# V as the stationary operand of the attention's second product, Wo ahead of the mixing by W2, four gathers of key rows issued early, and 34 matmuls on ones

**Profile.** The page is one execution under the profiler, slowest core; times in us unless marked ns, Lnnn a source line. Parts: engine busy times, 40 slices in busy tenths (PEclk is TensorE's granted clock), DMA queues, the critical chain, the costliest instruction groups (busy, mean ns, idle before and its releaser), DMA issues.

```text
span 193.0 us, 5683 instructions
## 1 busy us (share of the span) xinstructions
PE 121.3 (63%) x2462; PEld 101.1 (52%) x2462; DVE 85.6 (44%) x321; ACT 61.2 (32%) x160; POOL 60.7 (31%) x65
## 2 busy tenths in 40 slices
PE   7690099996560000002111588979999999899894
PEld 7580089884450000001000276958898888888763
DVE  4850547899930000000000167996575565656020
ACT  2230126559631000002000045846163472624110
POOL 4877300005787777777775000000000000000000
PEclk9969559999955555555555555558999999999999
DMA  6762830150144142351311000000000000000001
GB/s 198 234 217 67 216 120 14 57 167 4 35 129 116 45 144 54 102 143 46 124 36 39 0 0 3 5 3 3 20 14 31 7 31 25 11 31 3 31 16 42
DMA packets 10200, 12.47 MB, mean 65 GB/s; under 512 B 3400, under 2 KB 7890, under 8 KB 10176
## 3 DMA queue, kind: packets, MB, share of 16 engines
q0 software_dynamic: 3456, 6.74, 12.2%
q1 hardware_dynamic: 6432, 4.82, 8.0%
q10 hardware_dynamic: 288, 0.56, 0.9%
HBM read 13.38 MB, written 2.38 MB: 82 GB/s over the span
## 4 chain that ended last, share of the span: by engine, by line
PE 50%; issue 27%; ACT 7%; another core or an unknown queue 7%; DVE 3%; DMA 3%; POOL 1%; ACTq 0%
PE pp L883 10%; PE pp L865 8%; PE pp L749 8%; PE pp L911 5%; PE pp L929 3%; PE pp L898 3%; PE pp L921 3%; PE pp L743 2%; PE pp L822 2%; ACT pr L400 2%; PE pp L834 2%; PE pp L935 2%; DMA ii<-ints 2%; PE pp L852 1%
## 5 line engine op out<-in xcount | busy, mean ns | idle before, releaser
L258 POOL DMA_INDIRECT kvw<-kv_tok,oidx x40 | 40.1, 1003 | 35.7 <-DVE oidx L620 23.8
L865 PE MATMUL pp<-KT,qT 32*32 32x160 f32 x512 | 17.3, 361 | 50.6 <-issue 48.4
L651 DVE CUSTOM_DVE_ANT_0 sm<-pp,mask 128x160 f32<-128x160 f32 x64 | 16.4, 320 | 64.4 <-remote 55.4
L865 PEld LDWEIGHTS pp<-KT,qT 32*32 32x32 f32 x512 | 10.1, 119 | 56.6 <-issue 53.5
L400 ACT ACTIVATE pr<-sm,mn 128x160 f32<-128x160 f32 x64 | 22.4, 419 | 28.6 <-DVE mn L651 28.6
L883 PE MATMUL pp<-kvw,PT 32*64 32x33 f32 x1280 | 24.2, 228 | 0.6 <-issue 0.5
L749 PE MATMUL pp<-wqkv_sb,x0T 128*128 128x128 f32 (+1 forms) x96 | 18.4, 338 | 9.5 <-ACT x0T L296 9.2
L883 PEld LDWEIGHTS pp<-kvw,PT 32*64 32x64 f32 x1280 | 22.2, 144 | 3.2 <-issue 1.6
L749 PEld LDWEIGHTS pp<-wqkv_sb,x0T 128*128 128x128 f32 x96 | 15.5, 210 | 11.5 <-ACT x0T L296 9.6
L296 ACT ACTIVATE KT<-pp 128x640 f32<-128x640 f32 x8 | 5.5, 693 | 31.5 <-remote 30.3
L661 DVE STREAM_TRANSPOSE PT<-pr 128x640 f32<-128x640 f32 x16 | 13.3, 838 | 5.0 <-ACT pr L400 4.9
(11 more groups left out here) (159 smaller groups left out, 182.7 us busy)
## 6 DMA issues: line engine op xcount, KB each, us to landing
xs<-x SPq DMA_DIRECT2D x2, 512.0 KB
out<-sq SPq DMA_DIRECT2D x8, 128.0 KB, 1.8
kvw<-kv_tok,oidx POOLq DMA_INDIRECT x40
kv_tok<-kvn SPq DMA_DIRECT2D x2, 264.0 KB, 3.4
wqkv_sb<-wqkv ACTq DMA_DIRECT2D x1, 512.0 KB, 3.6
kv_tok<-kvn SPq DMA_DIRECT2D x2, 256.0 KB, 3.4
w_sb<-w SPq DMA_DIRECT2D x1, 384.0 KB
cst<-consts SPq DMA_DIRECT2D x1, 286.5 KB
```

What stands on the lines that cost most here:

```text
L258: pool.indirect_dma_start(out=dst, out_offset=None, in_=src, in_offset=bass.IndirectOffsetOnAxis(ap=idx, axis=0), **kw).then_inc(s, 16)
L651: v.tensor_tensor_reduce(out=sm[:, h, :], in0=ps[h // HPG][:, WQ * (h % HPG):WQ * (h % HPG) + WQ], in1=mask[:, n, :], scale=1.0, scalar=FA ...
L865: last = mm(ps[g][cols, WQ * a:WQ * a + WQ], qT[rows, n, a, cols], KT[rows, n % 2, b, :], start=True, stop=True, tile_position=(32 * g, 32 ...
```

**Old kernel.**

| | before |
|---|---|
| median of three executions | 195.77 us (194.25 to 200.06) |
| profiled execution, its own time | 194.98 us |
| span of the profile | 193.0 us |
| mean granted TensorE clock | 0.761 of full |
| TensorE matmul busy | 121.3 us in 2462 records |
| VectorE, ScalarE, GpSimd busy | 85.6, 61.2, 60.7 us |

**Task.**

```python
x = x + mix(x, W0[subject])                     # einsum bct,bcd->bdt: mixes the 32 tokens of a sequence
q, k, v = x @ Wq.T, x @ Wk.T, x @ Wv.T          # heads of 32; q and k: RMS norm, scale, rotary embedding
k_blocks, v_blocks = write(k, v, at=pos)        # pos = kv_len + t, into blocks of 16 rows
k_all, v_all = k_blocks[table], v_blocks[table] # 257 blocks of a sequence, gathered
p = softmax(where(in_window, q @ k_all.T / 16, -inf))
x = x + (p @ v_all) @ Wo.T
x = x + mix(x, W2[condition])                   # the same einsum with other weights
x = x + x @ W3.T + scale * (x @ A[adapter].T) @ Bm[adapter].T
```

**Patch.** In `pv`, V (32 x 32) becomes the stationary operand and PT (64 columns) the moving one, on all sixteen 32 x 32 tiles of the array; a second product with ones as the stationary operand gives the softmax sums. V rows lose their column of ones. The output comes transposed, so `wo_rows` applies Wo straight after the normalisation, x0 is added (`z_added`), and one mixing by I + W2 (`mixed`) follows; `x0_mixed`, `o_mixed`, `x2_out` and the second block-diagonal copy of W2 go. Four quads are issued before the first overlay, the gather of W2 after two of them, and its way through device memory after the stores of k and v. The rotary embedding of q goes in four units of two tiles. `keep_busy`, matmuls of 128 x 128 ones, runs in four places: 10, 12, 6 and 6 times.

```diff
-ROW = VAT + G * E_
+ROW = VAT + G * HD
@@ gpsimd
-            gather(w2r[:, :], w2, I("condb")[0:B], S["w2g"])
...
-            load_quads(0)
+            for i in range(2):
+                load_quads(i)
+            gather(w2r[:, :], w2, I("condb")[0:B], S["w2g"])
+            for i in range(2, HT):
+                load_quads(i)
...
-            load_quads(1)
...
-                if i < NT - 2:
-                    load_quads(i + 2)
+                if i < HT:
+                    load_quads(i + HT)
@@ vector
+                o, l = (pp[:, O_BANK:O_BANK + BPT, at:at + HPG * T].rearrange("p b (a t) -> p b a t", t=T)
+                        for at in (0, L_AT))
+                link(v.reciprocal(inv_l[:, :, :, :], l))
+                v.tensor_tensor(oT[:, :, :, :].rearrange("p a b t -> p b a t"), o, inv_l[:, :, :, :], ALU.mult)\
+                    .then_inc(S["on"], 1)
...
+                v.tensor_tensor(z_sb[:, :], ps[Z_BANK][:, M_AT:M_AT + D], x0k[:, n, :], ALU.add).then_inc(S["zs"], 1)
@@ tensor
-                        last = mm(ps[O_BANK + b % 2][half:half + 64, E_ * g:E_ * g + E_], PT[rows, n % 2, g, c, :],
-                                  kvw[rows, n, c, at:at + E_], start=(c == 0), stop=(c == NCH - 1),
-                                  tile_position=(32 * b, half))
...
+                for at in (L_AT, 0):
+                    for c in range(NCH):
+                        for b in range(BPT):
+                            for g in range(G):
+                                rows, out_rows_ = slice(32 * b, 32 * b + 32), slice(32 * g, 32 * g + 32)
+                                lhs = kvw[rows, n, c, VAT + HD * g:VAT + HD * g + HD] if at == 0 else ones[rows, 0:HD]
+                                last = mm(ps[O_BANK + b][out_rows_, at:at + HPG * T], lhs, PT[rows, n % 2, g, c, :],
+                                          start=(c == 0), stop=(c == NCH - 1), tile_position=(32 * b, 32 * g))
...
+                for a in range(HPG):
+                    last = mm(ps[Z_BANK][:, M_AT:M_AT + D], oT[:, a, :, :].rearrange("p b t -> p (b t)"), wo_sb[:, a, :],
+                              start=(a == 0), stop=(a == HPG - 1))
...
+                    last = mm(ps[X_BANK][:, M_AT + c * P:M_AT + (c + 1) * P], z_sb[:, c * P:(c + 1) * P], w2bd[:, n, :],
+                              start=True, stop=True)
...
+            pe.wait_ge(S["xke"], HT + 2)
+            keep_busy(Q_BANK, 10)
             keys(0)
-            pe.wait_ge(S["qte"], HT)
...
+            for n in range(NT + 2):
                 m = n - 2
                 if n < NT:
                     scores(n)
...
                 if m >= 0:
-                    o_mixed(m)
...
+                    adapters(m)
+                if 1 <= n <= NT:
+                    pv(n - 1)
+                    wo_rows(n - 1)
+                if m >= 0:
+                    y_out(m)
+                if n in (1, 3, 4):
+                    q_transposes(max(1, n - 1), Q_BANK)
+                if n < 3:
+                    keep_busy(X_BANK if n == 1 else Q_BANK, 12 if n == 0 else 6)
+                if n < NT - 1:
                     keys(n + 1)
+                if n == NT:
+                    mixed(n - 1)
                 if m >= 0:
...
                     y_done(m)
...
+                if 1 <= n < NT:
+                    mixed(n - 1)
```

More of the change, by code:

```diff
@@ L26 @@
 NSLOT = 11
-NX = 4
+NQ = 4
 TWW = 12
@@ L31 @@
 NU = NW * B
-E_ = HD + 1
 VAT = G * HD
-ROW = VAT + G * E_
+ROW = VAT + G * HD
 WQ = NCH * T
@@ L102, in program @@
         ts_ = sb("ts", [P, HT, D])
-        st = sb("st", [P, 4, 5, HT * H])
+        st = sb("st", [P, 2 + NQ, 5, HT * G])
         cosT = sb("cosT", [P, NT, 16])
@@ L154, in program @@
         PT = sb("PT", [P, 2, G, NCH, HPG * T])
-        rs = sb("rs", [P, H])
-        o_sb = sb("o_sb", [P, 2, 2, P])
-        om = sb("om", [P, 2, 2, HPG, T])
+        inv_l = sb("inv_l", [P, BPT, HPG, T])
+        oT = sb("oT", [P, HPG, BPT, T])
+        z_sb = sb("z_sb", [P, D])
         x2T = sq[:, 0:2, :].rearrange("p k (c s) -> p k c s", c=2)
@@ L163, in program @@
         ps = [pp[:, i, :] for i in range(8)]
[L164 to L169, removed]
+        O_BANK, Z_BANK, X_BANK, Y_BANK, Q_BANK = 4, 4, 5, 6, 7
+        K_AT, L_AT, M_AT, XA_AT = WQ * HPG, HPG * T, 128, 384
+        X0_BANKS = (6, 7, 4, 5)
+        names = ("ints consts fdata wqkv wo w3 ball msd i0 it tw dg qi bi bndg kvs w2g w2i w2s w2dl w2bd "
+                 "wr twr lw lk lke oi mask trig sin x0p x0s kp kve vp ve qp qe sqs ss rt cc rot xkp xke x2e "
+                 "w3i qtp qte ktp kte sp smn ex pt ob on zp zs x2p yap yae yp ye dch").split()
         S = {n: sem(n) for n in names}
@@ L190, in over, with unit_tiles @@
             return bass.AP(tensor=t.tensor, offset=t.offset + start, ap=[list(t.ap[0])] + [list(d) for d in dims])
-        def om_at(m, at, width):
-            return ps[OM_BANK if m in (0, NT - 1) else Y_BANK][:, OM_AT + at:OM_AT + at + width]
         def half_of(n):
             return slice(HT * n, HT * n + HT)
+        def unit_tiles(n):
+            return half_of(n) if n < 2 else slice(2 * (n - 2), 2 * (n - 2) + 2)
         def rope_operands(n):
-            nh, half, a = (G, n, 2) if n < 2 else (H, n - 2, 0)
-            tiles = half_of(half)
+            nh, a = (G, 2) if n < 2 else (H, 0)
+            tiles = unit_tiles(n)
+            count = tiles.stop - tiles.start
             at = D // 2 if n == 1 else 0
@@ L208, in table @@
                 return t[:, tiles, a:a + 2, :].rearrange("p i a d -> p i (a d)").unsqueeze(2)\
-                    .broadcast_to([P, HT, nh, HD])
+                    .broadcast_to([P, count, nh, HD])
             raw, rot = (heads(kvr[:, tiles, :]), heads(kvn[:, tiles, :])) if n < 2 else (heads(q[:, tiles, :]),) * 2
-            inv = st[:, n, 3, 0:nh * HT].rearrange("p (i h) -> p i h", h=nh).unsqueeze(3)\
-                .broadcast_to([P, HT, nh, HD])
+            inv = st[:, n, 3, 0:nh * count].rearrange("p (i h) -> p i h", h=nh).unsqueeze(3)\
+                .broadcast_to([P, count, nh, HD])
             if n < 2:
                 sqv = heads(sq, at)
-            elif n == 2:
-                sqv = over(pr[:, :, :, :, :], 0, (D, HT), (HD, H), (1, HD))
-            else:
-                sqv = over(sm[:, :, :], 0, (D, HT), (HD, H), (1, HD))
-            return raw, rot, heads(yn, at), heads(tc_, at), heads(ts_, at), table(CC), table(SS), inv, sqv
+            elif n < 4:
+                sqv = over(pr[:, :, :, :, :], 2 * D * (n - 2), (D, 2), (HD, H), (1, HD))
+            else:
+                sqv = over(sm[:, :, :], 2 * D * (n - 4), (D, 2), (HD, H), (1, HD))
+            y, tc, tsn = (heads(t[:, 0:count, :], at) for t in (yn, tc_, ts_))
+            return raw, rot, y, tc, tsn, table(CC), table(SS), inv, sqv
         @block.sync
@@ L248, in _ @@
                 sp.dma_start(tok_rows[:, half_of(half), 0:VAT], kvn[:, half_of(half), 0:VAT]).then_inc(S["kvs"], 16)
+            sp.wait_ge(S["w2i"], 1)
+            for h in range(HPG):
+                sp.dma_start(w2_b[h].rearrange("c m d -> m c d"),
+                             w2r[16 * h:16 * h + 16, :].rearrange("m (c d) -> m c d", c=T)).then_inc(S["w2s"], 16)
+            sp.wait_ge(S["w2s"], 16 * HPG)
+            for b in range(BPT):
+                sp.dma_start(w2d[32 * b:32 * b + 32, :, :], w2_b[b // HPG]).then_inc(S["w2dl"], 16)
             for m in range(NT):
@@ L340, in root @@
                 if n == 1:
-                    nc.scalar.activation(st[:, 0:2, 1, 0:G * HT], st[:, 0:2, 0, 0:G * HT], ACT.Sqrt)\
-                        .then_inc(S["rt"], 2)
+                    nc.scalar.activation(st[:, 0:2, 1, :], st[:, 0:2, 0, :], ACT.Sqrt).then_inc(S["rt"], 2)
+                elif n == 2:
+                    nc.scalar.activation(st[:, 2, 1, :], st[:, 2, 0, :], ACT.Sqrt).then_inc(S["rt"], 1)
                 else:
-                    nc.scalar.activation(st[:, n, 1, :], st[:, n, 0, :], ACT.Sqrt).then_inc(S["rt"], 1)
+                    nc.scalar.activation(st[:, 3:6, 1, :], st[:, 3:6, 0, :], ACT.Sqrt).then_inc(S["rt"], 3)
             x0T_out(0)
@@ L368, in x0_out, with qT_out @@
                 act.wait_ge(S["xkp"], i + 1)
-                acopy(x0k[:, i, :], ps[6 + i % 2][:, 0:256]).then_inc(S["xke"], 1)
+                acopy(x0k[:, i, :], ps[X0_BANKS[i % 4]][:, 0:256]).then_inc(S["xke"], 1)
+            def qT_out(c, bank):
+                act.wait_ge(S["qtp"], c + 1)
+                acopy(qT[:, 2 * c:2 * c + 2, :, :].rearrange("p i h t -> p (i h t)"), ps[bank][:, 0:512])\
+                    .then_inc(S["qte"], 1)
             for i in range(NT):
                 q_out(i)
[L373 to L377, removed]
+                if i in (1, 3, 5):
+                    squares(2 + i // 2)
             x0_out(0)
-            for i in range(1, NX):
+            root(2)
+            x0_out(1)
+            squares(5)
+            for i in range(2, NT):
                 x0_out(i)
```

(285 more changed lines are left out.)

33 lines of the change are left out of this document (6 added, 27 removed).

**Effect.**

| | before | after |
|---|---|---|
| median of ten executions | 195.44 us (194.25 to 202.66) | 260.47 us (257.64 to 263.21) |
| profiled execution | 194.98 us | 262.43 us |
| span of its profile | 193.0 us | 260.6 us |
| TensorE records | 2462 | 3746 |

The account below looks back on a forecast made before the run. It took an idle stretch until the gathers are through, then a nearly solid TensorE, to set the time. 2.0 us more a tile, 16 over eight, less 4.6, made some 11 us slower: 207 us, range 172 to 218.

Parts of the forecast that it names:

- The side: Whole kernel: slower, given a chance of 0.57, against 0.34 for faster and 0.09 for no change.
- The engines stand still again until the gathers are through: Compute engines, idle from about 57 to 110 us before: they idle again, since the change takes no gathers off.
- Two gathers out of their chain save 2 us: Chain of gathers: two of them leave it, saving about 2 us by the length of one.
- The mixing of x0 goes, 2.6 us less: Behind the stall: the mixing of x0 goes, 2 us and a little more in copies, counted as 2.6.
- PV at 12 ns a record, 3.9 us a tile: TensorE-bound tile loop: 320 records at an estimated 12 ns take 3.9 us instead of 2.6, 1.3 more a tile.
- The old spacing of 16 ns: PV in the tile loop: at this spacing 320 records take 5.2 us a tile, and the kernel about 217 us.
- TensorE waits 0.9 us for the normalisation: Between PV and Wo: TensorE waits for a reciprocal and a product, two VectorE operations of about 0.42 us.
- The clock: Matmuls on ones: they give some time back if the clock rises earlier; no size given.
- Wo costs 0.2 us less, and the matmuls on ones some us: Wo takes 0.87 us instead of 1.09; the matmuls on ones cost some us if the stall ends as before.
- The other side, 168 us with tiles worked on as they arrive: Gather stretch: if engines no longer stand still, most of the 50 us overlaps, about 168 us; faster had 0.34.

**Why the prediction was wrong.**

The changed kernel took 260.47 us where 195.44 were taken before, 1.334 times as long; 207 us had been predicted, in a range of 172 to 218. The side was right and the size was not.

**The main cause** is that the new PV has 320 records a tile instead of 160, and they come faster than TensorE gets its instructions. Within PV, after every 128 records (256 instructions, a weight load and a matmul each), TensorE stands for up to 2.3 us with no wait on another engine, while a 16 KB packet of instructions lands 1.2 to 1.6 us before it goes on, at every one of the pauses. With the product of ones, half of the records, left out, the kernel took 219.25 us, 41.2 less, and the standing fell from 22.0 us to 3.3, counted from 128 us on. By estimate, 1,280 records at 11.3 ns are another 14.5 us of the 41.2, and the rest probably goes with the clock. With that product kept and cut to one column of 64 it took 260.44 us: the columns are free, the instructions are not. The Trainium skill, "Runtime: NRT & Kernel Launch", section "Instruction fetch mechanics", says that instructions come in blocks of 256, 16 KB. The traces agree: ten packets more on the instruction queue for 2,568 instructions more. The Trainium skill also calls the cost of crossing a block mostly hidden. The kernel before agrees, with no wait of TensorE over 0.6 us in its loop; the changed one differs, with a pause of up to 2.3 us a block. Weight loads were not varied apart from their matmuls, but in the pauses no weight is loaded either.

Point by point:

- *The engines stand still again until the gathers are through.* Right: VectorE's first minimum came at 109.83 us, before at 110.25. What holds them for 50 us was not tried and stays open.
- *Two gathers out of their chain save 2 us.* They went, but the first overlay began at 47.22 us instead of 45.06, because its index was ready later, and the last gather ended at 104.50 instead of 104.65. Next to nothing was gained.
- *The mixing of x0 goes, 2.6 us less.* It went, but 24 records of matmuls on ones stood in its place on the chain for 5.30 us (from 110.95 us).
- *PV at 12 ns a record, 3.9 us a tile.* This is the term that failed. The array's rate was foreseen well, 11.3 ns within a burst, but PV took 7.3 us of a tile (155.19 to 162.50 us) against 2.6 before. The old spacing of 16 ns was read as a property of the records, and what else a record needs was not asked. The runs showed a supply of 128 records in no less than 3.45 us (157.86 to 161.31), 27 ns a record. A tile before had 266 records in 7.94 us, 128 in 3.8 us: it was already close to that limit, but nothing in its own trace waited for it.
- *TensorE waits 0.9 us for the normalisation.* It waited 2.3 us a tile. The reciprocal was priced like any VectorE operation on 128 x 256, 0.42 us, and took 1.77. Without it the kernel took 248.97 us, 11.5 less.
- *The clock.* The sum had no term for it in the loop. In each of the eight tiles the granted clock fell from 1.0 to 0.5 during or right behind the pauses in PV: Wo took 2.07 us, and 1.13 where no pause was left; W3 1.71 and 0.86. Leaving out the product of ones and the reciprocal together (199.46 us, 61.0 less) beats the two singly (41.2 and 11.5) by 8.3 us, most of it by this reading the clock's, which no run held fixed.
- *Wo costs 0.2 us less, and the matmuls on ones some us.* Wo's saving was lost to the clock. The 24 matmuls on ones inside the loop cost 4.6 us: without them the kernel took 255.84 us.
- *The other side, 168 us with tiles worked on as they arrive.* It did not come, since the standstill was the same.

With neither the product of ones nor the reciprocal the kernel is at 199.46 us, 4 us from the kernel before: these two, with the clock, are 61 of the 65 us. What makes up the last 4 was not looked for; the 24 matmuls on ones (4.6 us) or the three pauses left in PV (4.2 us) would each be enough, and which it is stays open.

**What to carry to other kernels.**

Packing small matmuls onto more tiles of the array makes each cheaper for the array and none cheaper to fetch: count a loop's TensorE instructions, weight loads included, and compare 256 of them with the time that the loop gives them (here 3.45 us for 256 was the least). Before a result is put straight back into TensorE's order, price the other engine's operations by their own kind, since a reciprocal isn't a product. Giving TensorE other work of the loop meanwhile was not tried here. A pause of 2 us in a loop can cost twice, once as itself and once in the slower clock behind it.

**What the runs showed of the hardware.**

- Instruction supply of TensorE: bursts of 128 records in 1.44 us, pauses of about 2 us between them, 3.45 to 4.0 us from one burst's start to the next. A 16 KB packet of instructions moved in about 1 us (0.95 in the tile shown), started 1.1 us into a burst, and the next burst followed 1.2 to 1.6 us after its end; no two of them overlapped.
- VectorE's reciprocal of 128 x 256 out of PSUM took 1.77 us, the product of the same size 0.43.
- The granted clock was at 0.5 after a pause of 2.0 us in PV (1.24 us just before it had left it at 1.0), and, in two tiles of four, after a wait of 2.3 us for VectorE with PV unbroken; in the changed kernel it was back at 1.0 by the next tile's scores.
